# Attention with products of the next pair: where the products stand among scores and values, and what the values and the sums wait for

## The edit

Units' products stand in two places of a step: ahead of its last score tile (there as one product of 128 weight columns instead of four of 32) and behind its values. `PLACES` gives (step, products ahead, products behind). Values wait for the exponential of their own tile instead of that of the last tile in the step. VectorE copies the sums out of bank 7 and inverts the copy; TensorE waits for the copy, ahead of step 3's scores.

```diff
-PLACES = (((3, 4), (4, 4)), ((5, 6, 7), (3, 3, 2)), ((8, 9, 10), (3, 3, 2)), ((11, 12), (4, 4)))
+PLACES = (((3, 1, 2), (4, 1, 2), (5, 2, 0)), ((5, 0, 2), (6, 1, 2), (7, 1, 2)),
+          ((8, 1, 2), (9, 1, 2), (10, 2, 0)), ((10, 0, 2), (11, 1, 2), (12, 1, 2)))
@@ vector_den
-            e.reciprocal(out=vd[:, 456:684], in_=bank(7)[:, 0:228]).then_inc(s_rc, 1)
+            e.tensor_copy(out=vd[:, 684:912], in_=bank(7)[:, 0:228]).then_inc(s_dc, 1)
+            e.wait_ge(s_dc, ci + 1)
+            e.reciprocal(out=vd[:, 456:684], in_=vd[:, 684:912]).then_inc(s_rc, 1)
@@ vector_attention
+                for (u, c0, c1) in STEPS[n][0]:
+                    if c1 == 8:
+                        vector_unit(e, u)
                 if k == 0 and n > 0:
 ...
-                for (u, c0, c1) in STEPS[n]:
+                for (u, c0, c1) in STEPS[n][1]:
@@ tensor_values
-                        if t == ts[0] and kb == 0 and q == 0:
-                            m._wait_ge(s_ex, TPP * p + TPC * c + ts[-1] + 1)
+                        if kb == 0 and q == 0:
+                            m._wait_ge(s_ex, i + 1)
@@ tensor_unit
-                for q in range(4):
-                    o = bank(7)[32 * q:32 * q + 32, 0:n]
+                for q in ((0,) if full else range(4)):
+                    cw = 128 if full else 32
+                    o = bank(7)[32 * q:32 * q + cw, 0:n]
 ...
-                    i = e.matmul(o, w, x, start=(c == 0), stop=(c == 7), tile_position=(0, 32 * q))
+                    if full:
+                        i = e.matmul(o, w, x, start=(c == 0), stop=(c == 7))
+                    else:
+                        i = e.matmul(o, w, x, start=(c == 0), stop=(c == 7), tile_position=(0, 32 * q))
@@ tensor_attention
+                if k == 3 and n > BPC:
+
+                    e.wait_ge(s_dc, n // BPC)
                 if n < NP * BPP:
-                    for t in step_tiles(k):
+                    ts = step_tiles(k)
+                    for t in ts:
+                        if t == ts[-1]:
+                            for (u, c0, c1) in STEPS[n][0]:
+                                tensor_unit(e, u, c0, c1, True)
                         tensor_score(e, p, c, t, TPP * p + TPC * c + t)
                 if n > 0:
                     tensor_values(e, n)
-                if k == 3 and n > BPC:
-
-                    e.wait_ge(s_rc, n // BPC)
-                for (u, c0, c1) in STEPS[n]:
-                    tensor_unit(e, u, c0, c1)
+                for (u, c0, c1) in STEPS[n][1]:
+                    tensor_unit(e, u, c0, c1, False)
```

More of the change, by code:

```diff
@@ L54, in place_steps @@
 def place_steps():
-    steps = [[] for _ in range(NP * BPP + 2)]
+    steps = [([], []) for _ in range(NP * BPP + 2)]
     for p in range(NP):
@@ L60, in place_steps @@
             pl = i * (4 * NCH - 1) // n
-            ks, cnt = PLACES[pl % 4]
             c0 = 0
-            for k, m in zip(ks, cnt):
-                steps[p * BPP + (pl // 4) * BPC + k].append((UBASE[p] + i, c0, c0 + m))
-                c0 += m
+            for k, before, behind in PLACES[pl % 4]:
+                for where, m in enumerate((before, behind)):
+                    if m:
+                        steps[p * BPP + (pl // 4) * BPC + k][where].append((UBASE[p] + i, c0, c0 + m))
+                        c0 += m
     return steps
@@ L74, in unit_no @@
     return UBASE[p] + UNITS[p].index((kind, g, 0))
-def units_before(n):
-    return sum(1 for s in STEPS[:n] for (_, _, c1) in s if c1 == 8)
 UDONE = [0]
 for _s in STEPS:
-    UDONE.append(UDONE[-1] + sum(1 for (_, _, c1) in _s if c1 == 8))
+    UDONE.append(UDONE[-1] + sum(1 for w in _s for (_, _, c1) in w if c1 == 8))
 SU = [26 * g for g in range(5)] + [127 + 5 * i for i in range(12)]
@@ L183, in build_program @@
         s_ud, s_ue = sem("s_ud"), sem("s_ue")
-        s_vd, s_dd, s_rc, s_nt, s_o = sem("s_vd"), sem("s_dd"), sem("s_rc"), sem("s_nt"), sem("s_o")
+        s_vd, s_dd, s_dc, s_rc, s_nt, s_o = sem("s_vd"), sem("s_dd"), sem("s_dc"), sem("s_rc"), sem("s_nt"), sem("s_o")
         s_tx = [sem("s_tx%d" % i) for i in range(3)]
@@ L891, in tensor_values, with tensor_unit @@
             m.then_inc(s_v, 1)
-        def tensor_unit(e, u, c0, c1):
+        def tensor_unit(e, u, c0, c1, full):
             p, kind, g, j = UNIT_OF[u]
@@ L902, in tensor_unit @@
             for c in range(c0, c1):
-                for q in range(4):
-                    o = bank(7)[32 * q:32 * q + 32, 0:n]
-                    xc = 4096 * (m % 2) + 512 * c
+                xc = 4096 * (m % 2) + 512 * c
+                for q in ((0,) if full else range(4)):
+                    cw = 128 if full else 32
+                    o = bank(7)[32 * q:32 * q + cw, 0:n]
                     if kind == "v":
                         a = xc + 128 * j + 32 * q
-                        w, x = xTg[:, a:a + 32], wvB[:, 1024 * c + 512:1024 * (c + 1)]
+                        w, x = xTg[:, a:a + cw], wvB[:, 1024 * c + 512:1024 * (c + 1)]
                     else:
                         a = 2048 * ((p + 1) % 2) + 256 * c + (128 if kind == "k" else 0) + 32 * q
-                        w = wkq[:, a:a + 32]
+                        w = wkq[:, a:a + cw]
                         x = xTg[:, xc + (508 if kind == "h" else 0):xc + 512]
-                    i = e.matmul(o, w, x, start=(c == 0), stop=(c == 7), tile_position=(0, 32 * q))
+                    if full:
+                        i = e.matmul(o, w, x, start=(c == 0), stop=(c == 7))
+                    else:
+                        i = e.matmul(o, w, x, start=(c == 0), stop=(c == 7), tile_position=(0, 32 * q))
             if c1 == 8:
```

## What the kernel has to compute

```python
v = x @ w_v + b_v
# windowed attention (64 tokens) with w_wqk, and:
q, k = split(x @ w_qk + b_qk)            # 16 heads of 64, L = 8192, batch 2
dots = q @ k.T + g_bias                  # bias per key
out = softmax(dots) @ v
return (wout + out) @ w_out + b_out      # then the feed-forward layer
```

## Baseline

| | |
|---|---|
| median of 3 runs | 2774.5 us (2770.39 to 2947.0) |
| profiled execution, time | 2772.34 us |
| its span, slowest core | 2769.8 us |
| PE busy | 2442.1 us (88%) |
| ACT busy | 2243.4 us (81%) |
| DVE busy | 799.5 us (29%) |
| attention's exponentials (L1128) | 2304, 1921.6 us busy, 97.6 us idle before them |
| mean granted clock, core 4 | 0.984 |

### One profiled run, no edit

How to read it: one execution, slowest core, us unless ns; L and a number is a source line. 1 busy time by engine, 2 the same in 40 slices (tenths; PEclk the granted TensorE clock), 3 DMA queues, 4 the chain that set the end, 5 groups by cost and what they waited for, 6 DMA issues and landing times.

```text
span 2769.8 us, 104471 instructions; the slowest of 8 cores (2754.7 to 2769.8 us)
## 1 busy us (share of the span) xinstructions
PE 2442.1 (88%) x48107; PEld 1427.1 (52%) x48107; DVE 799.5 (29%) x1257; ACT 2243.4 (81%) x2698; POOL 105.2 (4%) x112
## 2 busy tenths in 40 slices
PE   3999686999899989999999999889898988877998
PEld 1445443556565555565555555555555554443443
DVE  3656564112122211222112111111111110116665
ACT  3333465899899989999999999999999999984453
POOL 1000001000000000000000000000000020002100
PEclk9999899999999999999999999999999999998999
DMA  9310585231322142132034122212312262010101
GB/s 209 114 62 17 163 286 192 107 124 41 86 95 85 32 132 79 48 103 82 29 109 147 50 78 105 84 53 94 116 49 71 98 127 41 3 48 15 61 39 54
DMA packets 69624, 244.37 MB, mean 88 GB/s; under 512 B 21828, under 2 KB 28100, under 8 KB 52808
## 3 DMA queue, kind: packets, MB, share of 16 engines
q1 hardware_dynamic: 32936, 185.26, 18.9%
q0 software_dynamic: 36256, 52.43, 8.5%
HBM read 214.61 MB, written 41.94 MB: 93 GB/s over the span
## 4 chain that ended last, share of the span: by engine, by line
ACT 47%; PE 42%; DVE 5%; issue 3%; DMA 2%; SPq 0%; POOL 0%; DVEq 0%; ACTq 0%; POOLq 0%
ACT Pr L1128 46%; PE PS L878 7%; PE PS L857 7%; PE PS L913 7%; PE PS L701 4%; PE PS L685 4%; PE PS L887 3%; PE PS L995 2%; PE PS L986 2%; DVE bst L330 2%; PE PS L976 2%; PE PS L951 2%; DVE vst L357 1%; DMA wkq<-w_qk 1%; DMA hm<-hmask 1%
## 5 line engine op out<-in xcount | busy, mean ns | idle before, releaser
L1128 ACT ACTIVATE Pr<-PS 128x912 bf16<-128x912 f32 x2304 | 1921.6, 971 | 97.6 <-PE PS L857 97.2
L857 PE MATMUL PS<-qT,kT 64*128 64x228 bf16 x9216 | 714.3, 262 | 131.8 <-ACT Pr L1128 124.6
L878 PE MATMUL PS<-Pr,Vp 128*32 128x228 bf16 x18432 | 752.7, 264 | 34.9 <-DMA Vp<-v_d 14.0
L887 PE MATMUL PS<-Pr,f 128*32 128x228 bf16 x9216 | 623.5, 259 | 4.9 <-issue 4.9
L857 PEld LDWEIGHTS PS<-qT,kT 64*128 64x128 bf16 x9216 | 322.6, 94 | 586.4 <-ACT Pr L1128 506.9
L878 PEld LDWEIGHTS PS<-Pr,Vp 128*32 128x32 bf16 x18432 | 403.7, 95 | 187.8 <-issue 155.0
L913 PE MATMUL PS<-xTg,wkq 128*32 128x512 bf16 (+1 forms) x4704 | 310.2, 370 | 18.7 <-DMA wkq<-w_qk 11.7
L484 DVE TENSOR_SCALAR kT<-PS,bqk_s 128x512 bf16<-128x512 f32 x112 | 84.1, 751 | 702.2 <-PE PS L913 702.2
L887 PEld LDWEIGHTS PS<-Pr,f 128*32 128x32 bf16 x9216 | 252.2, 98 | 9.8 <-issue 9.5
L685 PE MATMUL PS<-wvB,xTg 128*128 128x512 bf16 x648 | 159.2, 394 | 25.2 <-ACT xTg L1059 25.2
L504 DVE RECIPROCAL vd<-PS 128x228 f32<-128x228 f32 x72 | 114.0, 1583 | 197.1 <-PE PS L922 197.1
(11 more groups left out here) (146 smaller groups left out, 1619.5 us busy)
## 6 DMA issues: line engine op xcount, KB each, us to landing
xTg<-xT_d SPq DMA_DIRECT2D x112, 1024.0 KB, 4.9
Vp<-x_k SPq DMA_DIRECT2D x12, 2048.0 KB, 13.6
xT_d<-xTg SPq DMA_DIRECT2D x16, 1024.0 KB, 5.7
v_d<-vst POOLq DMA_DIRECT2D x32, 512.0 KB, 4.9
Vp<-v_d POOLq DMA_DIRECT2D x32, 512.0 KB, 7.7
kT<-x_k SPq DMA_DIRECT2D x4, 2048.0 KB, 10.1
E<-x_k SPq DMA_DIRECT2D x3, 2048.0 KB, 12.1
y<-Vp SPq DMA_DIRECT2D x12, 512.0 KB, 2.7
```

The lines of the kernel that those rows point to most:

```text
L857: m = e.matmul(PS[:, o:o + CW], kT[64 * h:64 * h + 64, k0:k0 + 128], qT[64 * h:64 * h + 64, qs:qs + CW], start=True, stop=True, tile_posit ...
L878: m = e.matmul(PS[32 * q:32 * q + 32, 3072:3072 + CW], Vp[:, v0 + 32 * q:v0 + 32 * q + 32], Pr[:, a:a + CW], start=(t == 0 and kb == 0), s ...
L887: m = e.matmul(PS[32 * q:32 * q + 32, 3072 + CW:3072 + 2 * CW], f16[:, kb:kb + 1].broadcast_to((128, 32)), Pr[:, a:a + CW], start=False, s ...
L1128: a = e.activation(out=Pr[:, 912 * (i % 6):912 * (i % 6) + 912].rearrange("p (h m) -> p h m", h=2), in_=bank(2 * (i % 3), 2).rearrange("p ...
```

## Forecast, written ahead of the run

ScalarE's exponentials were taken to bound the attention stage. Closing gaps of 0.25 and 0.16 us over 72 chunks wins 30 us, of which shape changes eat say 15: 2760 us predicted, range 2725 to 2798.

## Measured

Slower: a run takes 2.5% more time than it did.

The changed kernel takes 2847.3 us (median; lowest 2842.74 us) against 2778.57 us: ratio 1.0252, 95% interval 1.0224 to 1.0280, slower. The ratios leave out the executions in which one half of the chip ran at a lower granted clock, which a median may include, so runs are compared by their ratios.

A forecast was written before the change was run, and what follows sets the result against it.

The forecast's parts named there:

- The bound and the ceiling: Attention stage: ScalarE's exponentials work 26.83 of a full chunk's 27.67 us; the gaps, 60 us over 72 chunks, are nearly all winnable.
- At most three products behind the values, and values that wait per tile, should close 0.25 and 0.16 us: Two ScalarE gaps near the chunk's seam, after the two-tile step and after a four-product step, close: 30 us over 72 chunks.
- The wait for VectorE's eviction: At step 8 a unit waits for VectorE's 0.75 us eviction; counted only in the way to 2840 us.
- the strongest way to the other side: Shape changes and step 8's eviction wait make TensorE limit every filled chunk, 1 us each: 2840 us; slower by over 2%, 0.08.
- The price of a shape change: Products ahead of the last score tile add tile-shape changes, 0.1 us each, two in each of eight steps: 1.6 us a chunk.
- the pooling of 1.4 us of slack over a chunk: TensorE's 1.6 us of shape changes a chunk was set against some 1.4 us of slack, eating say 15 of 30 us.
- The wait for the copy: TensorE waits for the copied sums ahead of step 3's scores; about 0.4 us of gap stays, also in pairs with few units.

## Review

### Why the prediction missed

The main cause of the loss is the new placement of the units' products. With the old placement back, and everything else as changed, the kernel took 1.0061 of the time before instead of 1.0252, so the placement costs 1.9%, 53 us, where the prediction had it win 30 us and lose 15 of them again. Most of the rest comes with the copy of the sums, for which TensorE waits ahead of step 3's scores: with the old placement, the kernel with the copy took 1.0061 and the one without it 1.0008 of the time before. Values that wait per tile are worth nothing that the time shows (1.0008, interval 0.9978 to 1.0037, alone).

A filled chunk (one with four whole units of products, six in each of the first four pairs) took 27.67 us before and 29.30 us after. It can be taken apart by kernels that undo the change one after the other. The last two columns are the length of the attention stage in its first four and its last four pairs, by the starts of the exponentials, as medians of the eight cores in one profiled execution:

| kernel | filled chunk, us | step, us | time ratio | pairs 1 to 4, us | pairs 5 to 8, us |
|---|---|---|---|---|---|
| changed | 29.30 | | 1.0252 | 1075.8 | 1003.9 |
| one product of step 8 moved behind the values | 28.62 | 0.68 | 1.0220 | 1060.9 | 1004.0 |
| the other seven single products moved behind too, same number in each step | 28.39 | 0.23 | 1.0133 | 1052.7 | 994.2 |
| old placement (no two units in one step) | 27.76 | 0.63 | 1.0061 | 1036.2 | 989.4 |
| and the sums inverted from PSUM, TensorE waiting behind step 3's values | 27.60 | 0.16 | 1.0008 | 1029.8 | 974.6 |
| and the values' wait as before | 27.67 | -0.07 | 1 | 1031.2 | 975.7 |

So 45 us of the loss lie in the first four pairs, nearly all of it the placement's (1075.8 to 1036.2). Of the 28 us in the last four, which have fewer units and in the end none, the copy of the sums and its wait make 15 (989.4 to 974.6).

Point by point:

- **The bound and the ceiling were right.** ScalarE's exponentials set the pace, 26.83 us of 27.67 us, and the gaps between them were what could be won. The loss is in the same place: idle time before the exponentials went from 97.6 to 157.2 us, and their busy time rose by 12.8 us as more of them stand alone.
- **"At most three products behind the values, and values that wait per tile, should close 0.25 and 0.16 us": this step failed.** The gap of 0.16 us did close. The other was laid to the values' wait, but with per-tile waits alone it went from 0.24 to 0.17 us only. And what the new placement adds at its seams was not counted: steps 5 and 10 now hold the end of one unit and the start of the next, four products in each, and step 10 has only two tiles. TensorE needs 2.57 us for it while ScalarE has 1.68 us of exponentials, and a gap of 0.80 us follows. Taking two products out of step 10 alone brought that to 0.37 us and the chunk down by 0.34 us.
- **The wait for VectorE's eviction was named only as part of the strongest way to the other side, and it is real.** All units share one PSUM bank. A unit that starts ahead of step 8's last score tile meets the eviction (0.75 us) of the one that ended behind step 7's values; TensorE stood 0.53 us, and a step took 3.13 us instead of 2.55 us. Moving that one product behind the values took 0.68 us off the chunk and 16 us off the attention stage. That run also takes the two changes of tile shape out of the step, about 0.19 us (next point).
- **The price of a shape change was right, and what it ate was about as forecast; the gain that it was to be taken from was not there.** From two score tiles over one product to the end of the last score tile TensorE took 1.12 us (1215.65 to 1216.77), three score tiles alone 0.69 us (1206.41 to 1207.10 before); a product behind the values cost 0.24 us (four in 0.96 us, 1208.00 to 1208.96 before), so one ahead cost 0.19 us more, against 0.2 us assumed (0.1 us a change, two changes; eight steps of ten were counted). That the price fits is in part luck: the 0.12 us that it was taken from can't be read from the rows that the prediction gives. The weight loads stand 0.19 and 0.23 us on either side of the 128x128 product, and none stands between values and products of the same 128x32 tiles. The Trainium skill says that changing the tiling mode drains TensorE (TensorEngine Tiling (Array Packing), Key Properties); these waits agree with it. The prediction let the changes eat 15 us; undoing seven of the eight single ones gave back 24 us by the ratios (1.0220 to 1.0133) and 18 us of the attention stage, though only 0.23 us of a filled chunk. The step that failed here is the pooling of 1.4 us of slack over a chunk: a filled step now takes TensorE 2.55 us, and three exponentials take 2.47 us where nothing holds ScalarE up (26.35 us for 32 in the last pair before). So lateness that arises at steps 8 and 10 isn't won back in the steps behind them. That last sentence is argued from these two figures; no run tests it alone.
- **The wait for the copy was undersized, and in another place.** Forecast were 0.4 us of gap instead of the 0.43 us before, no change in filled chunks. Measured were 0.59 us (0.41 us with the old placement), and in the last pair, which has no units, a gap of 0.59 us where there was none: its chunk took 27.04 us, and 26.35 us, as before, with the wait moved ahead of step 3's last score tile. That move gave back 14 us by the ratios (1.0202 instead of 1.0252), and 0.19 us in a filled chunk (29.30 to 29.11 us). The prediction said that the gap would come in pairs with few units, but put no term for it into the sum: the copy and its wait cost 15 us in the last four pairs.
- **The time that the prediction gave for the strongest way to the other side, 2840 us, is close to the 2847 us measured,** and by luck in part. Its reasons were the shape changes and the wait at step 8, and both are there: 16 us of the attention stage for step 8 and 18 us for the other seven single products. The work of two units in steps 5 and 10 and the copy's wait, some 20 us each, were missing. And 1 us a filled chunk gives 65 us only if nearly all 72 chunks are filled; 24 are, and they lost 1.63 us each. It was given a chance of 0.08, and the range ended at 2798 us.

Left open: in which waits of the less filled chunks the other seven single products cost what they do. In a filled chunk they cost 0.23 us, 24 x 0.23 = 6 us in all, of the 18 us of the attention stage. The form of the products ahead (one of 128 columns instead of four of 32) was not tried by itself, so the cost of a product ahead is that of its place and form together.

### What to carry to other kernels

When filler work is moved among the steps of a kernel that another engine paces, check each step against what that engine has buffered then, the short step at the seam first; here slack summed over a chunk didn't make up for a step that ran late. Work that reuses one buffer needs the time of its eviction between the last use and the next, and a filler moved earlier in a step takes just that time away. A wait should stand directly ahead of the instruction that needs it; put ahead of the instructions that feed the bottleneck, it cost 0.69 us a chunk here in the pair without filler work.

### What the runs showed of the hardware

- A weight load of 32 columns is recorded at 94 to 98 ns on average, one of 128 columns at 94 to 101 ns. The Trainium skill (TensorE: Matmul & The Clock Gate, LDWEIGHTS (loading the stationary operand)) gives columns / 1.2 ns, an estimate of 27 and 107 ns; the records come near it for 128 columns and not for 32. Part of the loads is hidden: the four matmuls of one product start 0.24 us before those of the next (sixteen in 0.96 us), less than four loads of 95 ns one after the other.
- Where ScalarE had run out of work, the first exponential started 0.41 us after the scores of its step (1206.41 to 1206.82 before, 1226.44 to 1226.85 after). So a step whose scores start late by some time costs ScalarE a gap 0.41 us longer than that.
